# Thirty of 64 feed-forward tiles in pairs: seven products of quarters in place of eight

### What does this kernel compute?

```python
x = x + _L0_attn_ref(_layernorm(x), Wq, Wk, Wv, Wo, rms_w)
x = x + _L0_ffn_ref(_layernorm(x), W1, W2, W3)

def _L0_ffn_ref(x, W1, W2, W3):          # D = 2048, H = 8192
    up_gate = jnp.einsum('bsd,hd->bsh', x, W1)
    up_lin = jnp.einsum('bsd,hd->bsh', x, W3)
    hidden = jax.nn.silu(up_gate) * up_lin
    hidden = fwht(hidden)                # length 8192
    return jnp.einsum('bsh,dh->bsd', hidden, W2)
```

### What was edited?

Tiles 2 to 31 are formed in 15 units of two tiles. A unit is two half units: gate (`w1`), then lin (`w3`). A half unit splits the weights of its two tiles by tile and by halves of the 2,048 columns, and x by halves of columns and of tokens; the four quarters of the result (128 x 512 each) come from seven products of 8 matmuls each in Winograd's form, four sums of weight quarters, four differences of x that are formed once, and seven additions of products. The products go through a ring of six PSUM banks. The plan of the butterflies is changed: in the units 2 pairs in a gate step and 3 in a lin step, elsewhere 5. `hid` gets its rows in the order of the tiles, and the waits count whole tiles only (`whole`).

```diff
+ST0, ST1 = 2, 32
+UNITS = (ST1 - ST0) // 2
+ST_FREED = [0, 1, 2, 3, 5, 6, 7]
+STEPS = [(5, []), (5, [0])]
+for _u in range(UNITS):
+    STEPS += [(2, []), (3, [ST0 + 2 * _u - 2, ST0 + 2 * _u - 1] if _u else [1])]
+STEPS += [(5, [ST1 - 2, ST1 - 1])] + [(5, [mi - 1]) for mi in range(ST1 + 1, 64)]
...
+    sb = psum_stage(*[(f"sb{i}", 512, F32) for i in range(8)])
+    st_ring = [sb[i] for i in (4, 5, 6, 7, 2, 3)]
...
         def hadamard(mi):
-            e.wait_ge(s("gated"), mi + 1)
+            if ST0 <= mi < ST1:
+                e.wait_ge(s("st_gated"), 4 * ((mi - ST0) // 2) + 3 + (mi - ST0) % 2)
+                e.wait_ge(s("hid_evac"), mi)
+            else:
+                e.wait_ge(s("gated"), whole(mi) + 1)
...
+        def product(h, i, w0, xs):
+            n = 7 * h + i
+            if n >= 6:
+                before, j = (n - 6) // 7, (n - 6) % 7
+                if j:
+                    e.wait_ge(s("st_add"), 7 * before + ST_FREED[j])
+                else:
+                    e.wait_ge(s("st_snap"), before + 1)
+            for k in range(8):
+                mm = e.matmul(st_ring[n % 6][:, :], wst[h % 3][:, w0 + k * 128:w0 + (k + 1) * 128], xs[k],
+                              start=(k == 0), stop=(k == 7))
+            mm.then_inc(s("st_mm"), 1)
+
+        def half_unit(h):
+            u, lin = h // 2, h % 2
+            e.wait_ge(s(f"st_landed{h % 3}"), 32 * (h // 3 + 1))
+            if h == 0:
+                e.wait_ge(s("gated"), 1)
+                e.wait_ge(s("hid_evac"), 1)
+            product(h, 0, 0, x_block(0, 0))
+            e.wait_ge(s("st_sum"), 4 * h + 4)
+            if h == 0:
+                e.wait_ge(s("st_comb"), 4)
+            product(h, 1, 5120, x_comb(t2x))
+            if not lin:
+                hadamard(2 * u if u else 1)
+            product(h, 2, 1024, x_block(1, 0))
+            product(h, 3, 2048, x_comb(t3x))
+            if h == 0:
+                e.wait_ge(s("gated"), 2)
+            if not lin and u:
+                hadamard(2 * u + 1)
+            product(h, 4, 4096, x_comb(t1x))
+            product(h, 5, 6144, x_block(1, 1))
+            product(h, 6, 3072, x_comb(t4x))
...
         for mi in range(64):
             par = mi % 2
+            if ST0 <= mi < ST1:
+                half_unit(mi - ST0)
+                continue
             if mi >= 2:
...
+                if mi == ST1:
+                    e.wait_ge(s("st_add"), 14 * UNITS)
+                else:
+                    e.wait_ge(s("hid_evac"), mi - 1)
                 ffn_half(pg[par], wb1[par], 0)
...
+        def snapshot(h):                                  # ScalarE
...
+            e.activation(out=st_c[lin][:, :], in_=st_ring[7 * h % 6][:, :], func=AF.Copy).then_inc(s("st_snap"), 1)
+        def silu_quarter(u, i):
+            src = (gs1, gs1, gu2, gu3)[i]
...
+            e.activation(out=gsil[tile][:, HALF[half]], in_=src[:, :], func=AF.Silu).then_inc(s("st_silu"), 1)
...
+        def comb(i):                                      # VectorE, 128 x 4096 each
...
+                e.tensor_sub(t(t1x), x(0, 1), x(0, 0)).then_inc(s("st_comb"), 1)
...
+        def weight_sum(h, i):
+            w = wst[h % 3]
+            a11, a12, a21, a22, s1, s2, s4 = [w[:, j * 1024:(j + 1) * 1024] for j in range(7)]
...
+            out, p, q, op = ((s1, a21, a22, ALU.add), (s2, s1, a11, ALU.subtract), (a21, a11, a21, ALU.subtract),
+                             (s4, a12, s2, ALU.subtract))[i]
+            e.tensor_tensor(out, p, q, op).then_inc(s("st_sum"), 1)
+        def partial(h, i):
+            _, p6, p2, p7, p5, p3, p4 = [st_ring[(7 * h + j) % 6] for j in range(7)]
+            c, u2, u3 = st_c[lin], st_u2[lin], st_u3[lin]
+            e.wait_ge(s("st_mm"), 7 * h + (2, 3, 4, 5, 5, 6, 7)[i])
...
+            out, p, q = ((u2, c, p6), (c, c, p2), (u3, u2, p7), (u2, u2, p5), (c, u3, p5), (u2, u2, p3),
+                         (u3, u3, p4))[i]
+            e.tensor_add(out[:, :], p[:, :], q[:, :]).then_inc(s("st_add"), 1)
+        def gate_quarter(u, i):
+            src = (ls1, ls1, lu2, lu3)[i]
...
+            e.tensor_mul(htmp[tile][:, HALF[half]], gsil[tile][:, HALF[half]], src[:, :]).then_inc(s("st_gated"), 1)
...
+        comb(0)
+        comb(1)
         for mi in range(64):
+            if ST0 <= mi < ST1:
+                h = mi - ST0
+                u = h // 2
+                if h:
+                    partial(h - 1, 6)
+                if h % 2 == 0 and h:
+                    gate_quarter(u - 1, 3)
+                next_sum(h, 0)
+                next_sum(h, 1)
+                partial(h, 0)
+                next_sum(h, 2)
+                take_pairs(mi, 0, h % 2 == 0)
+                partial(h, 1)
+                if h % 2:
+                    gate_quarter(u, 0)
+                next_sum(h, 3)
+                partial(h, 2)
+                take_pairs(mi, h % 2 == 0, h % 2 + 1 + (h % 2 == 0))
+                partial(h, 3)
+                partial(h, 4)
+                if h % 2:
+                    gate_quarter(u, 1)
+                partial(h, 5)
+                if h % 2:
+                    gate_quarter(u, 2)
+                take_pairs(mi, 2, 3)
+                continue
...
+                src = (w1_h, w3_h)[h % 2].ap()            # GpSimd's DMA queue
+                for tile in range(2):
+                    e.dma_start(out=wst[h % 3][:, tile * 2048:(tile + 1) * 2048],
+                                in_=src[MORDER[ST0 + h // 2 * 2 + tile]]).then_inc(s(f"st_landed{h % 3}"), 16)
```

More of the change, by code:

```diff
@@ L136, with whole, butterfly_plan @@
 LEVELS = [32, 16, 8, 4, 2]
-def butterfly_plan(most):
+ST0, ST1 = 2, 32
+UNITS = (ST1 - ST0) // 2
+def whole(mi):
+    return mi if mi < ST0 else mi - (ST1 - ST0)
+ST_FREED = [0, 1, 2, 3, 5, 6, 7]
[3 more added lines that the diff above has]
+STEPS += [(5, [ST1 - 2, ST1 - 1])] + [(5, [mi - 1]) for mi in range(ST1 + 1, 64)]
+def butterfly_plan():
     level = [-1] * 64
@@ L152, in climb @@
         climb(c ^ LEVELS[l], l + 1)
-    for mi in range(64):
+    for most, tiles in STEPS + [(0, [63])]:
+        for mi in tiles:
+            level[MORDER[mi]] = 0
+            climb(MORDER[mi], 0)
         take, waiting[:] = waiting[:most], waiting[most:]
         by_step.append(take)
[L157 to L162, removed]
+    return by_step[:64], waiting
+STEP_PAIRS, LAST_PAIRS = butterfly_plan()
 def butterfly_slots():
-    slot = list(range(64))
-    spare = [64, 65]
+    slot = [2 + MORDER.index(c) for c in range(64)]
+    spare = [0, 1]
     moves = []
@@ L292, in build_program @@
     raw, wsum = [raw0, raw1, raw2, raw3], [s0, s1, s2, s3]
+    ws0, ws1, ws2, t1x, t2x, gs1, gu2, gu3 = place(
+        124 * KB, *[(f"wst{i}", 7168, BF16) for i in range(3)], ("t1x", 4096, BF16), ("t2x", 4096, BF16),
+        ("gs1", 512, F32), ("gu2", 512, F32), ("gu3", 512, F32))
+    ls1, lu2 = place(36 * KB, ("ls1", 512, F32), ("lu2", 512, F32))
+    (lu3,) = place(44 * KB, ("lu3", 512, F32))
+    (t3x,) = place(48 * KB, ("t3x", 4096, BF16))
+    (t4x,) = place(196 * KB, ("t4x", 4096, BF16))
+    wst = [ws0, ws1, ws2]
+    st_c, st_u2, st_u3 = [gs1, ls1], [gu2, lu2], [gu3, lu3]
     wdif = place(0, *[(f"wdif{i}", 1024, BF16) for i in range(16)])
@@ L316, in xcol, with hadamard_bank @@
         return (actX, (r - 8) * 2048) if r >= 8 else (preX, r * 2048)
+    def hadamard_bank(mi):
+        return pg[1] if ST0 <= mi < ST1 else pg[mi % 2]
     def row(k):
@@ L379, in sync_program @@
             e.wait_ge(s(f"x1_stored{i}"), 16 * times)
-        e.wait_ge(s("lin_mm"), 64)
+        e.wait_ge(s("lin_mm"), whole(64))
         for mb in range(4):
@@ L515, in hadamard @@
         def hadamard(mi):
-            e.wait_ge(s("gated"), mi + 1)
+            if ST0 <= mi < ST1:
[3 more added lines that the diff above has]
+                e.wait_ge(s("gated"), whole(mi) + 1)
             for half in range(2):
-                mm = e.matmul(pg[mi % 2][:, HALF[half]], H128s[:, :], htmp[mi % 2][:, HALF[half]], start=True, stop=True)
+                mm = e.matmul(hadamard_bank(mi)[:, HALF[half]], H128s[:, :], htmp[mi % 2][:, HALF[half]], start=True,
+                              stop=True)
@@ L519, in hadamard, with x_block, x_comb @@
             mm.then_inc(s("had_mm"), 1)
+        def x_block(khalf, thalf):
+            v = actX[:, thalf * 8192:(thalf + 1) * 8192].rearrange("p (c k t) -> p k c t", c=4, k=16)
+            return [v[:, khalf * 8 + k] for k in range(8)]
+        def x_comb(t):
+            v = t[:, :].rearrange("p (c k t) -> p k c t", c=4, k=8)
+            return [v[:, k] for k in range(8)]
+        def product(h, i, w0, xs):
[10 more added lines that the diff above has]
+            mm.then_inc(s("st_mm"), 1)
@@ L539, in tensor_program @@
             par = mi % 2
+            if ST0 <= mi < ST1:
+                half_unit(mi - ST0)
+                continue
             if mi >= 2:
-                e.wait_ge(s(f"w1_landed{par}"), 16 * (mi // 2 + 1))
```

(156 more changed lines are left out.)

### What did one profiled run look like?

How to read it: one execution, slowest core, us unless ns; L and a number is a source line. 1 busy time by engine, 2 the same in 40 slices (tenths; PEclk the granted TensorE clock), 3 DMA queues, 4 the chain that set the end, 5 groups by cost and what they waited for, 6 DMA issues and landing times.

```text
span 2117.5 us, 27278 instructions; the slowest of 8 cores (2112.5 to 2117.5 us)
## 1 busy us (share of the span) xinstructions
PE 2078.1 (98%) x10240; PEld 968.0 (46%) x10240; DVE 745.3 (35%) x1406; ACT 353.0 (17%) x582; POOL 141.0 (7%) x270
## 2 busy tenths in 40 slices
PE   4999999999999999999999999999999999999999
PEld 2445445444454444444444444444444444444444
DVE  4556345345445421222412145313321382121212
ACT  4644104114123221111111111111111000000000
POOL 0001010010010000000000000000000010000000
PEclk9999999999999999999999999999999999999999
DMA  9726254053098644444444444444454576465561
GB/s 239 188 61 118 46 85 76 18 102 59 20 144 193 203 101 79 70 77 73 72 78 71 79 70 77 73 73 77 71 99 80 115 129 145 80 116 114 106 129 43
DMA packets 104480, 203.78 MB, mean 96 GB/s; under 512 B 57760, under 2 KB 57888, under 8 KB 100256
## 3 DMA queue, kind: packets, MB, share of 16 engines
q0 software_dynamic: 37920, 137.90, 39.0%
q1 hardware_dynamic: 66432, 64.13, 11.0%
HBM read 308.95 MB, written 16.78 MB: 154 GB/s over the span
## 4 chain that ended last, share of the span: by engine, by line
PE 96%; DMA 2%; ACT 1%; issue 0%; DVE 0%; SPq 0%; ACTq 0%; DVEq 0%; POOLq 0%
PE pj L466 25%; PE pg L510 21%; PE pl L510 21%; PE pout L586 20%; PE pj L493 5%; PE pg L518 1%; DMA xa<-xr 1%; DMA raw<-w_t 1%; ACT xna L607 1%; PE ptr L451 1%; ACT preX L620 0%; PE pkv L401 0%; PE psc L412 0%; PE po L438 0%; PE po L437 0%
## 5 line engine op out<-in xcount | busy, mean ns | idle before, releaser
L510 PE MATMUL pg<-actX,wb 128*128 128x512 bf16 x2048 | 452.8, 379 | 0.0
L510 PE MATMUL pl<-actX,wb 128*128 128x512 bf16 x2048 | 452.8, 379 | 0.0
L510 PEld LDWEIGHTS pg<-actX,wb 128*128 128x128 bf16 x2048 | 200.4, 98 | 241.6
L510 PEld LDWEIGHTS pl<-actX,wb 128*128 128x128 bf16 x2048 | 200.4, 98 | 241.6
L901 DVE TENSOR_TENSOR htmp<-gsil,pl 128x1024 bf16<-128x1024 bf16 x64 | 78.2, 1222 | 658.1 <-PE pl L510 658.1
L586 PE MATMUL pout<-wsum,hid 128*128 128x512 bf16 x1024 | 284.2, 379 | 2.9 <-DVE wsum L878 1.6
L586 PE MATMUL pout<-wdif,hid 128*128 128x512 bf16 x1024 | 283.8, 379 | 0.0
L685 ACT ACTIVATE gsil<-pg 128x1024 bf16<-128x1024 f32 x64 | 65.5, 1024 | 764.2 <-PE pg L510 764.2
L586 PEld LDWEIGHTS pout<-wsum,hid 128*128 128x128 bf16 x1024 | 100.1, 98 | 124.2 <-issue 3.9
L586 PEld LDWEIGHTS pout<-wdif,hid 128*128 128x128 bf16 x1024 | 100.2, 98 | 120.8
L878 DVE TENSOR_TENSOR wsum<-raw 128x1024 bf16<-128x1024 bf16 x64 | 44.2, 690 | 252.1 <-PE pout L586 234.9
(11 more groups left out here) (82 smaller groups left out, 1336.7 us busy)
## 6 DMA issues: line engine op xcount, KB each, us to landing
wb<-w_t POOLq DMA_DIRECT2D x128, 512.0 KB, 5.1
raw<-w_t POOLq DMA_DIRECT2D x68, 512.0 KB, 6.8
xa<-xr SPq DMA_DIRECT2D x16, 1024.0 KB, 9.8
wA<-wk POOLq DMA_DIRECT2D x16, 512.0 KB, 13.3
wB<-wv POOLq DMA_DIRECT2D x16, 512.0 KB, 12.5
wC<-wq POOLq DMA_DIRECT2D x16, 512.0 KB, 20.8
xb<-xr SPq DMA_DIRECT2D x8, 1024.0 KB, 6.7
x_s<-xb SPq DMA_DIRECT2D x8, 1024.0 KB, 5.4
```

Of the source, the lines that this page charges most:

```text
L510: mm = e.matmul(dst[:, HALF[half]], w[:, k * 128:(k + 1) * 128], actX[:, half * 8192:(half + 1) * 8192].rearrange("p (c k t) -> p k c t", ...
```

### How long did it take before?

| | |
|---|---|
| Time, median of 3 runs | 2117.05 us (2116.68 to 2118.08) |
| The profiled execution: its own time | 2119.11 us |
| Its span on the slowest core | 2117.5 us (2112.5 to 2117.5 over the cores) |
| Granted TensorE clock, 8 cores | 0.996 to 0.998 |
| TensorE matmul busy | 2078.1 us, 98% of the span, 10,240 matmuls |
| VectorE busy | 745.3 us, 35% |
| ScalarE busy | 353.0 us, 17% |
| Chain that ended last | PE 96%, DMA 2%, ACT 1% |
| of it, gate and lin matmuls (L510) | 21% and 21% |

### What was predicted before the run?

The prediction took TensorE to bound the feed-forward stage. From 2117 us it took off 52 for the removed matmuls and added 5 for the stage's beginning and end, giving 2070 us, range 2064 to 2086.

### Faster or slower?

The kernel now needs 1.5% less time.

The changed kernel took 2085.5 us (2084.8 to 2085.6) against 2117.3 us before: a ratio of 0.985, 95% interval 0.983 to 0.987, 31.8 us faster. The forecast was 2070 us.

A forecast was written before the change was run, and what follows sets the result against it.

The forecast's parts named there:

- TensorE bounds the feed-forward tiles: In the feed-forward stretch TensorE is busy for 100.00 of 100 us at a granted clock of 1.00.
- 240 fewer matmuls of 0.215 us: In the feed-forward stage, 30 of 64 tiles lose an eighth of their matmuls, saving 51.6 us.
- 13 new operations of 0.69 us: On VectorE, sums and quarter gates add 9.0 us per half unit; with butterflies, 12.4 us where full, against TensorE's 12.5.
- the small stalls that were forecast: In full steps of the units, small TensorE stalls were expected, with six ring banks letting VectorE lag some microseconds.
- The stage's beginning and end: 2 to 5 us allowed for four differences of x before the first products and last additions before the next whole tile.
- The strongest way to slower: In 30 half units, VectorE at 15.3 us becomes the limit, losing 1.1 us each: 2150 us; chance of slower 0.04.

### Why was the prediction right in its direction and short by 15 us?

The kernel came out at 2085.5 us, where 2070 was forecast: inside the range of 2064 to 2086, but at its edge, and the gain was 31.8 us instead of 47. That it came out inside is luck, as no term of the forecast and none of its ways to slower holds the wait that took 18 us. The main cause of the gain is the 240 TensorE matmuls that went; the main cause of the shortfall is six weight loads, issued ahead of the last transpose of x, which made TensorE wait.

- *TensorE bounds the feed-forward tiles, and 240 fewer matmuls of 0.215 us are worth 51.6 us.* Right. Two tiles went from 28.49 to 25.04 us, 15 times, which is 51.8 us; with an eighth product put back (the last of the seven run twice) the unit took 28.49 us again and the span, a median of four cores, was 52.5 us longer.
- *VectorE, with 13 new operations of 0.69 us in each half unit, stays just below TensorE.* Right, with more room than forecast. The fullest unit has VectorE busy for 22.8 of 25.04 us, where the forecast had 24.8. The operations cost 0.68 to 0.69 us each as expected; in the trace one that doesn't depend on the one ahead starts some 0.60 us after it, which counting them at their full length overlooked. TensorE waited nowhere inside the units, so the small stalls that were forecast did not come.
- *The stage's beginning and end cost 2 to 5 us: the differences of x ahead of the first products, and the last additions ahead of the next whole tile.* This is the step that failed: the two together cost 19.5 us. The end cost 1.3 us, TensorE's wait for the last additions, as thought. The differences of x cost nothing: with the early loads held back, the first product started as the tile ahead of it ended. But the beginning cost 18.2 us on the slowest core through a path that the forecast didn't look at. The new weight buffers lie where the attention part keeps its data, so their first loads are issued the moment that part ends, and three buffers of two loads each are empty at once. At that moment the last of the eight DMA transposes that bring x to `actX` is still to come, and TensorE needs it about 8 us after its issue. Ahead of it lie six loads of 512 KB; it landed 23.6 us after its issue (760.77 to 784.34) in place of 4.5, TensorE waited 15.5 us, and its clock fell to 0.50, which made the next 16 matmuls 2.7 us longer.
- *The strongest way to slower, VectorE operations of 1.0 us each with their waits*, did not come: they took 0.69 us.

That the loads are the cause, and not the new program around them, was shown from both sides. With nothing but a wait that holds the loads until the transpose has landed, the changed kernel took 2066.8 us, a ratio of 0.976 (0.974 to 0.979) to the kernel before, and the wait was gone. With nothing but six such loads added to the kernel before, its span (median of four cores) grew by 18.8 us, from 2113.5 to 2132.3 us. With two of the six left early, TensorE still waited, 0.9 to 2.7 us.

While GpSimd's six loads and SyncE's transpose were both under way, the busy share of the core's 16 DMA engines was 1.04 to 1.05 (from 760 to 780 us). The Trainium skill states on the page "DMA: Bandwidth & Descriptors", section "Issuing engines are not separate DMA queues", that DMAs started by different engines run on the same 16 DMA engines and interleave. This trace agrees: 3.17 us of issuing on GpSimd's queue delayed a transfer of SyncE's by 19 us (23.6 in place of 4.5).

TensorE had worked at a granted clock of 1.00 up to the wait; the clock falls to 0.50 in the wait, is still at 0.51 from 785 to 790 us, when the matmuls have begun again, and is back at 1.00 one group of 16 later, from 790 to 795 us. The Trainium skill describes such a gate on the page "TensorE: Matmul & The Clock Gate", section "Part 1: The HAM clock gate": activity lifts the throttle, and idling brings the lower of two clocks back. The trace agrees, with a cost of 2.7 us beside the wait's 15.5.

### What carries over to other kernels?

When a change gives a stage its own buffers, look at when their first loads can start and what else is on the DMA engines then: a prefetch that is early by 10 us is worth nothing if the stage needs it 28 us later, and it can cost a transfer that is needed now. List the short transfers on which the bounding engine depends at each change of stage, with their spare time (here 3.5 us), and hold bulk loads back behind them. Fewer matmuls on a TensorE that is busy throughout paid in full here (51.8 us), because the engine that takes on the additions fits under the new, shorter time (22.8 of 25.04 us); look for that before you count on it.

### What did the runs show of the hardware?

- Loads ahead of a transpose cost it 2.3 to 3.3 us each: from issue to landing it took 4.4 to 4.6 us with none ahead, 9.1 to 10.8 us with two and 22.3 to 24.4 us with six loads of 512 KB each (written as bf16, read as float32). The instruction that issues it was itself held up: it lasted 1.8 to 1.9, 6.6 to 7.8 and 17.8 to 19.6 us.
- A short wait can cost more than itself: where TensorE waited 2.6 or 2.7 us for x its granted clock fell and the next 16 matmuls took 1.7 us more, and where it waited 0.9 or 1.1 us the clock stayed at 1.00 (the four cores with two loads left early).
- VectorE's additions of a PSUM bank to a float32 tile (128 x 512) took 0.68 us, the same as additions of 128 x 1,024 bf16 in SBUF (0.69 us); the groups of the changed kernel, with the busy us, the mean ns and the idle time ahead of them:

```profile
L1052 DVE TENSOR_TENSOR wst<-wst 128x1024 bf16<-128x1024 bf16 x120 | 82.3, 687 | 3.2
...
L1070 DVE TENSOR_TENSOR lu<-lu,sb 128x512 f32<-128x512 f32 x60 | 40.8, 680 | 0.2 <-PE sb L577 0.2
```
